# Product stage of a quantised feed-forward layer: up integers made in place before the gated ones, and three of eight products on GpSimd

### Which function is being tuned?

```python
def act_qdq(x):
    qmax = 2.0 ** (ACT_BITS - 1) - 1.0            # ACT_BITS = 16
    scale = jnp.maximum(jnp.max(jnp.abs(x)) / qmax, 1e-12)
    return jnp.clip(jnp.round(x / scale), -qmax - 1.0, qmax) * scale
...
x = act_qdq(x)
up = act_qdq(x @ lpbq_dequant(w_up).T)            # (2, 1024, 768)
gate = act_qdq(x @ lpbq_dequant(w_gate).T)
sig = fixed_qdq_u16(jax.nn.sigmoid(gate))
gate = act_qdq(gate * sig)
o = act_qdq(gate * up)
return o @ lpbq_dequant(w_down).T
```

### Which lines change?

The order of the two maxima is swapped: that of up is reduced over the partitions first, after the up values of the last quarter, and its scale is made before the rest of that quarter's gated values. ScalarE then writes the up integers over the up values themselves (16-bit for the first half of the features, 32-bit for the second), those of quarters 0 and 1 before the gated scale is known. GpSimd makes the products of the second half for quarters 0 to 2, as 32-bit integers; VectorE makes the other five and takes all eight maxima. The loops over the quarters are unrolled, and the rounding of the products is two instructions, one for each half.

```diff
@@ -53,7 +53,7 @@
 NOWHERE = 1 << 20
 GATHERS = (1, 1, 2, 4, 4, 4, 4, 3)
 AHEAD = 12
-MX, MG, MZ, MU, MP = 1, 2, 3, 4, 5
+MX, MG, MU, MZ, MP = 1, 2, 3, 4, 5
 CSC, K1, V1S, WRT_, WGT_, GMS = 1, 2, 3, 4, 5, 6
 
 
@@ -144,6 +144,7 @@
         self.scal_z = sem("scal_z")
         self.nzu_done = sem("nzu_done")
         self.p_done = sem("p_done")
+        self.pp_done = sem("pp_done")
         self.tq_p = sem("tq_p")
         self.no_done = sem("no_done")
         self.dn_ps = sem("dn_ps")
@@ -350,8 +351,10 @@
         HF = 3 * QB
         ng = part(TMP, 0, [P, 2, HF], I16)
         sig = TMP[:, :].rearrange("p (a b) -> p a b", a=2)[:, :, HF:2 * HF]
-        nz = part(TMP, 0, [P, 2, HF], I16)
-        nu = part(TMP, HF, [P, 2, HF], I16)
+        nz = [part(TMP, 0, [P, 2, HF], I16), part(TMP, HF, [P, 2, HF], I32)]
+        NU = [BIGU[:, :].bitcast(I16).rearrange("p (j n) -> p j n", j=FJ)[:, 0:3, :],
+              BIGU[:, :].bitcast(I32).rearrange("p (j n) -> p j n", j=FJ)[:, 3:6, :]]
+        PR = [GT[:, 0:3, :], BIGG[:, :].bitcast(I32).rearrange("p (j n) -> p j n", j=FJ)[:, 3:6, :]]
         y3 = part(TMP, 0, [P, 4, D])
 
 
@@ -462,6 +465,17 @@
             return p // TB * TB + (p + NEAR) % TB
 
 
+        def gated_int(q, h):
+            return nz[h][:, q % 2, :].rearrange("p (j n) -> p j n", j=3)
+
+        def up_int(q, h):
+            o = q * QB if h else 2 * q * QB
+            return NU[h][:, :, o:o + QB]
+
+        def product(eng, q, h):
+            return eng.tensor_tensor(PR[h][:, :, q * QB:(q + 1) * QB], gated_int(q, h), up_int(q, h), ALU.mult)
+
+
         s = Signals(sem)
         block = ctx.enter_context(nc.Block())
 
@@ -519,7 +533,8 @@
             sp.dma_start(WR, chunks(a["L1_ffn_w_red"])).then_inc(s.ld_late, 16)
 
             sp.wait_ge(s.ext_stored, 16)
-            sp.wait_ge(s.p_done, 2 + 2 * NQB)
+            sp.wait_ge(s.p_done, NQB + 1)
+            sp.wait_ge(s.pp_done, NQB - 1)
             for n in range(NEAR):
                 sp.dma_start(BN[:, NB - 1, n * HK:(n + 1) * HK].rearrange("p (h k) -> p h k", h=H),
                              bass.AP(tensor=ext_d.tensor, offset=n * P, ap=[[1, P], [EXT, H], [1, KEYS]])).then_inc(s.ld_near, 16)
@@ -646,8 +661,12 @@
             quantised(2, 0)
             quantised(2, 1)
             all_max(MG)
+            all_max(MU)
             all_max(MZ)
-            all_max(MU)
+            for q in range(NQB - 1):
+                pool.wait_ge(s.nzu_done, 2 * q + 2)
+                pool.wait_ge(s.p_done, q + 1)
+                product(pool, q, 1).then_inc(s.pp_done, 1)
             all_max(MP)
             pool.wait_ge(s.k1_sb, 1)
             K1B = K1T[:, :, :].rearrange("p c (b k) -> p c b k", b=NB)
@@ -822,16 +841,25 @@
             for g in range(3):
                 copy(FW[:, (6 + g) * 512:(7 + g) * 512], pb[g], s.wT_ps, 6 + g + 1, s.wT_sb)
             copy(CTXLT, pb[3][:, 0:2 * NB * KEYS].rearrange("p (c n) -> p c n", c=CH), s.ctxL_ps, 1, s.ctxL_sb)
+            def up_ints(q, h):
+                act.activation(up_int(q, h), UT_[:, 3 * h:3 * h + 3, q * QB:(q + 1) * QB], ACT.Copy, scale=sc[:, 17:18])
+
+            def gated_ints(q, h):
+                if q >= 2:
+                    act.wait_ge(s.pp_done if h else s.p_done, q - 1)
+                act.activation(gated_int(q, h), GT[:, 3 * h:3 * h + 3, q * QB:(q + 1) * QB], ACT.Copy,
+                               scale=sc[:, 15:16]).then_inc(s.nzu_done, 1)
+
+            act.wait_ge(s.scal_u, 1)
+            for q in range(2):
+                for h in range(2):
+                    up_ints(q, h)
             act.wait_ge(s.scal_z, 1)
-            with act.Fori(0, NQB) as q:
+            for q in range(NQB):
                 for h in range(2):
-                    act.wait_ge(s.p_done, 2 * q + h + 1)
-                    act.activation(nz[:, h, :].rearrange("p (j n) -> p j n", j=3),
-                                   GT[:, 3 * h:3 * h + 3, ds(q * QB, QB)], ACT.Copy, scale=sc[:, 15:16])
-                    act.wait_ge(s.scal_u, 1)
-                    act.activation(nu[:, h, :].rearrange("p (j n) -> p j n", j=3),
-                                   UT_[:, 3 * h:3 * h + 3, ds(q * QB, QB)], ACT.Copy,
-                                   scale=sc[:, 17:18]).then_inc(s.nzu_done, 1)
+                    if q >= 2:
+                        up_ints(q, h)
+                    gated_ints(q, h)
 
             copy(WRT, pb[6][0:G, 0:D], s.l1_ps, WRT_, s.wrT_sb)
             copy(WGNT[:, :], pb[6][0:G, D:D + E], s.l1_ps, WGT_, s.wgT_sb)
@@ -1188,41 +1216,55 @@
             c.enter(0, FJ - 2 + 4)
             gate_quarter(0, True)
             c.leave(1)
-            with dve.Fori(1, NQB) as q:
+            with dve.Fori(1, NQB - 1) as q:
                 c.enter(q - 1, FJ + 4)
                 gate_quarter(q)
-            c.leave(NQB - 1)
+            c.leave(NQB - 2)
+            q = NQB - 1
+            mark0 = rounded(q, 0)
+            largest_up(q, 0)
+            largest_up(q, 1)
             dve.wait_ge(s.um_ps, 2)
-            dve.wait_ge(s.dve_step, c.base)
-            dve.tensor_reduce(sc[:, 4:5], amZ[:, :], AX.X, ALU.max).then_inc(s.am_sb, 1)
-            dve.tensor_reduce(sc[:, 6:7], amU[:, :], AX.X, ALU.max).then_inc(s.am_sb, 1)
+            dve.wait_ge(s.dve_step, c.base + c.n)
+            dve.tensor_reduce(sc[:, 4:5], amU[:, :], AX.X, ALU.max).then_inc(s.am_sb, 1)
+            gated(q, 0, mark0)
+            dve.wait_ge(s.ar_sb, MU)
+            step_of(16, sc[:, 5:6], sc[:, 10:11])
+            dve.sem_inc(s.scal_u, 1)
+            mark1 = rounded(q, 1)
+            largest_gated(q, 0)
+            gated(q, 1, mark1)
+            largest_gated(q, 1)
+            dve.wait_ge(s.dve_step, c.base + c.n)
+            dve.tensor_reduce(sc[:, 6:7], amZ[:, :], AX.X, ALU.max).then_inc(s.am_sb, 1)
             dve.wait_ge(s.ar_sb, MZ)
-            dve.sem_inc(s.p_done, 2)
-            step_of(14, sc[:, 5:6], sc[:, 12:13])
+            step_of(14, sc[:, 7:8], sc[:, 12:13])
             dve.sem_inc(s.scal_z, 1)
-            dve.wait_ge(s.ar_sb, MU)
-            step_of(16, sc[:, 7:8], sc[:, 10:11])
-            dve.sem_inc(s.scal_u, 1)
             scalar(18, sc[:, 14:15], ALU.mult, sc[:, 16:17])
 
-            with dve.Fori(0, NQB) as q:
-                c.enter(q, 2)
-                for h in range(2):
-                    dve.wait_ge(s.nzu_done, 2 * q + h + 1)
-                    dve.tensor_tensor(GT[:, half(h), ds(q * QB, QB)], nz[:, h, :].rearrange("p (j n) -> p j n", j=3),
-                                      nu[:, h, :].rearrange("p (j n) -> p j n", j=3), ALU.mult).then_inc(s.p_done, 1)
-                for h in range(2):
-                    dve.wait_ge(s.p_done, 2 + 2 * q + h + 1)
-                    c.mark(dve.tensor_reduce(amP[:, ds(2 * q + h, 1)], GT[:, half(h), ds(q * QB, QB)], AX.XY, ALU.max,
-                                             apply_absolute_value=True))
-            c.leave(NQB)
-            dve.wait_ge(s.dve_step, c.base)
+            def largest_product(q, h, ready, n):
+                dve.wait_ge(ready, n)
+                c.mark(dve.tensor_reduce(amP[:, 2 * q + h:2 * q + h + 1], PR[h][:, :, q * QB:(q + 1) * QB], AX.XY, ALU.max,
+                                         apply_absolute_value=True))
+
+            for q in range(NQB):
+                dve.wait_ge(s.nzu_done, 2 * q + 1)
+                product(dve, q, 0).then_inc(s.p_done, 1)
+                largest_product(q, 0, s.p_done, q + 1)
+                if q:
+                    largest_product(q - 1, 1, s.pp_done, q)
+            dve.wait_ge(s.nzu_done, 2 * NQB)
+            product(dve, NQB - 1, 1).then_inc(s.p_done, 1)
+            largest_product(NQB - 1, 1, s.p_done, NQB + 1)
+            dve.wait_ge(s.dve_step, c.base + c.n)
             dve.tensor_reduce(sc[:, 8:9], amP[:, :], AX.X, ALU.max).then_inc(s.am_sb, 1)
             dve.wait_ge(s.ar_sb, MP)
             step_of(19, sc[:, 9:10], sc[:, 18:19])
             def product_steps(o, n):
-                b = GT[:, :, ds(o, n)]
-                dve.tensor_scalar(b, b, sc[:, 20:21], MAGIC, ALU.mult, ALU.add).then_inc(s.tq_p, 1)
+                for h in range(2):
+                    ins = dve.tensor_scalar(GT[:, half(h), ds(o, n)], PR[h][:, :, ds(o, n)], sc[:, 20:21], MAGIC,
+                                            ALU.mult, ALU.add)
+                ins.then_inc(s.tq_p, 1)
             for t in range(2):
                 product_steps(t * P, P)
             with dve.Fori(1, 2 * NQB) as q:
```

### What does the profiler show before the change?

One profiled execution on the slowest core, in us unless ns is written; L12 is line 12 of the kernel. 1 busy time (PEld: TensorE's weight loads), 2 busy tenths in 40 slices (PEclk: granted clock), 3 DMA queues, 4 the chain that ended last, 5 costly groups with the idle time before them and its releaser, 6 DMA issues.

```text
span 525.8 us, 7271 instructions
## 1 busy us (share of the span) xinstructions
PE 431.5 (82%) x2132; PEld 293.3 (56%) x2133; DVE 340.3 (65%) x741; ACT 252.2 (48%) x442; POOL 115.9 (22%) x135
## 2 busy tenths in 40 slices
PE   3797759999997102999999999999893599999992
PEld 3596634444444001888857766677561256766771
DVE  1849787436999699745566687665876335556452
ACT  2344345558984784601365666655652242342310
POOL 4423123400000000311086000100011535453122
PEclk9957569999998755899999999999996599999998
DMA  7900000000001004000199000000007221121000
GB/s 230 234 2 1 1 1 2 0 0 0 0 0 53 0 0 97 1 1 0 19 385 395 1 2 0 1 1 1 1 1 241 62 61 64 50 66 44 20 27 0
DMA packets 27385, 27.15 MB, mean 52 GB/s; under 512 B 11579, under 2 KB 23554, under 8 KB 27107
## 3 DMA queue, kind: packets, MB, share of 16 engines
q1 hardware_dynamic: 25155, 21.73, 13.1%
q0 software_dynamic: 2208, 5.14, 3.4%
HBM read 22.63 MB, written 5.15 MB: 53 GB/s over the span
## 4 chain that ended last, share of the span: by engine, by line
PE 59%; DVE 13%; issue 6%; ACT 6%; DVEq 1%; POOL 1%; DMA 1%; ACTq 0%; POOLq 0%
PE bank L1492 48%; PE bank L1732 4%; PE bank L1539 2%; PE bank L1926 2%; ACT big_u L726 2%; DVE big_g L1159 2%; PE bank L1750 1%; ACT tmp L832 1%; DVE amU L1171 1%; DVE amZ L1165 1%; DVE big_g L1212 1%; DVE mx L1307 1%; DVE big_g L1308 1%; ACT tmp L829 1%; DVE amP L1216 1%
## 5 line engine op out<-in xcount | busy, mean ns | idle before, releaser
L1492 PE MATMUL bank<-yT,ffn_w 128*128 x192 | 85.0, 605 | 4.0 <-ACT yT L726 2.8
L726 ACT ACTIVATE big_u<-bank 77x512 f32<-77x512 f32 (+3 forms) x102 | 57.1, 582 | 31.1 <-PE bank L1732 24.3
L1492 PEld LDWEIGHTS bank<-yT,ffn_w 128*128 128x128 f32 x192 | 37.1, 194 | 50.8 <-issue 49.4
L1492 PE MATMUL bank<-ffn_w,big_u 128*128 128x256 f32 x192 | 45.3, 397 | 6.9 <-ACT big_u L726 6.9
L1492 PEld LDWEIGHTS bank<-ffn_w,big_u 128*128 128x128 f32 x192 | 38.1, 200 | 12.7 <-ACT big_u L726 7.0
L1492 PE MATMUL bank<-big_g,yT 128*128 x92 | 44.3, 626 | 0.7 <-issue 0.7
L726 ACT ACTIVATE yT<-bank 128x256 f32<-128x256 f32 (+1 forms) x51 | 21.4, 467 | 46.4 <-PE bank L1539 32.4
L1492 PE MATMUL bank<-big_u,yT 128*128 x184 | 41.8, 380 | 1.6 <-DVE yT L1455 1.6
L1492 PE MATMUL bank<-k_blockdiag,big_g 128*128 128x308 f32 x128 | 40.1, 429 | 2.3 <-DVE big_g L1308 2.2
L891 ACT ACTIVATE big_g<-big_g 128x308 f32<-128x308 f32 x64 | 29.0, 456 | 25.9 <-DVE big_g L1308 25.4
L967 ACT ACTIVATE yT<-yT 128x512 f32<-128x512 f32 x23 | 14.5, 630 | 55.8 <-DVE yT L1451 55.8
(11 more groups left out here) (264 smaller groups left out, 808.1 us busy)
## 6 DMA issues: line engine op xcount, KB each, us to landing
big_g<-in_L_ffn_W SPq DMA_DIRECT2D x1, 4096.0 KB, 13.4
big_u<-in_L_ffn_W SPq DMA_DIRECT2D x1, 4096.0 KB, 25.0
x_rows<-in_x SPq DMA_DIRECT2D x2, 1024.0 KB, 7.3
ffn_w<-in_L_ffn_b SPq DMA_DIRECT2D x1, 2048.0 KB, 26.0
tmp<-bias_by_distance SPq DMA_DIRECT2D x2, 616.0 KB, 5.7
token_rows<-x_rows SPq DMA_DIRECT2D x1, 1032.0 KB, 7.3
tmp<-in_L_ffn_b SPq DMA_DIRECT2D x1, 1024.0 KB, 5.1
token_rows<-x_rows SPq DMA_DIRECT2D x1, 774.0 KB, 9.5
```

The lines of the kernel that those rows point to most:

```text
L726: act.activation(out_, in_, ACT.Copy, **k).then_inc(done, 1)
L1492: return pe.matmul(out_, lhsT=lhsT, rhs=rhs, start=first, stop=last)
```

### How long did it take before?

| what | value |
|---|---|
| median of 3 runs | 526.23 us (524.97 to 527.30) |
| profiled execution: its own time, its span | 527.87 us, 525.8 us |
| busy over the span: PE, DVE, ACT, POOL | 82%, 65%, 48%, 22% |
| busy from 174 to 207 us (33 us): PE, DVE, ACT, POOL | 1.19, 28.65, 24.95, 0.35 us |
| granted TensorE clock, 174 to 207 us | 0.54 |
| first matrix product of the down projection | 208.65 us |
| four TENSOR_SCALAR of L1008 at 58.67 us, GpSimd idle | 1.38 us |

### What was expected?

VectorE's products and maxima were taken to bound the product stage, and its end the kernel's: -5.2 -0.3 +1.3 +0.2 = -4.0 us, taken as -3.7 for a slightly later start, giving 522.5 us, range 518.5 to 527.5.

### Faster or slower?

About level: a run takes 0.45% less time than it did.

| | before | after |
|---|---|---|
| median, 20 runs each on the same chip | 527.11 us (524.88 to 528.00) | 524.80 us (522.68 to 525.73) |
| ratio, 95% interval | | 0.9955 (0.9943 to 0.9968) |
| profiled execution: its own time, its span | 527.87 us, 525.8 us | 522.68 us, 520.9 us |
| last quarter's first rounding of the sigmoid starts (common point) | 160.29 us | 157.47 us |
| from there to the first product | 17.28 us | 17.09 us |

The kernel is 2.3 us faster, 0.45%. The two spans differ by 4.9 us, but 2.8 of that lie ahead of the common point: the profiled execution of before had a mean granted TensorE clock of 0.87 up to 160 us, that of after, the fastest of its 20, had 0.90. So times are counted from that point. The final maximum comes 2.53 us earlier, the down projection 2.20 us and the end of the span 2.08 us (363.43 us from the point, 365.51 before).

A forecast was written before the change was run, and what follows sets the result against it.

The forecast's parts named there:

- the range: Whole kernel: predicted time between 518.5 and 527.5 us, around 522.5 us.
- Faster by over 0.5%: Whole kernel: outcome given chance 0.60, against 0.23 for within 0.5% and 0.17 for slower by over 0.5%.
- VectorE's chain of products and maxima sets the stage's end: Product stage: eight products and eight maxima of 1.75 and 1.74 us make 28 of its 31 us.
- three products are 5.2 us of it: Product stage: three products removed from VectorE save 5.2 us.
- First product 0.3 us earlier: Start of products: early up integers leave one ScalarE pass, mostly paid for by the up scale's steps; 0.3 us gained.
- VectorE held up by GpSimd for 1.3 us: Product stage: VectorE's next product waits 1.0 to 1.5 us for GpSimd's first, which has one maximum beside it; 1.3 summed.
- GpSimd's two other products hide beside two maxima each: Product stage: GpSimd's other two products, estimated 3 us each, should hide beside two maxima (3.5 us).
- The split of the rounding costs 0.2 us: Behind the product stage: rounding in two instructions delays the first down projection by about 0.2 us.
- the stage's end moves the kernel's end one for one: Product stage to kernel end: TensorE has nothing to do until the products' scale is known, so gains carry over fully.
- the forecast's sum of 4.0 us: Whole kernel: -5.2 -0.3 +1.3 +0.2 = -4.0 us, taken as -3.7 for a slightly later start.

### Why was the prediction nearly right, and where it was not?

The forecast was 3.7 us faster; 2.3 were measured, and the time of 524.8 us lies in the range. Faster by over 0.5%, the case that was given 0.60, was missed by little: it is 0.45%. The main cause of what was measured is that VectorE makes three products fewer, which cost it 5.2 us before, and of which 2.1 us are left in this kernel: with all eight products back on VectorE the stage from the first product to the final maximum took 27.76 us against 25.67, and the kernel 527.0 us, no faster than before.

- That VectorE's chain of products and maxima sets the stage's end, and that three products are 5.2 us of it: right. With all products on VectorE the sixteen instructions run without a gap.
- First product 0.3 us earlier, since the second scale's steps eat most of what the early up integers save: right, 0.19 us: from the last reduction of the gated maxima to the first product it takes 1.86 us less (3.27 against 5.13), and ahead of that reduction, where the up scale's steps now stand, 1.67 us more.
- VectorE held up by GpSimd for 1.3 us, once, while GpSimd's two other products hide beside two maxima each: this step failed, 3.12 us were lost. GpSimd's product takes 3.45 us, not 3.0. And it was taken to start when it may, while the first starts 2.4 us later: the trace has a change of configuration at 171.9, where the reduction of the gated maximum ends, and the product 6.8 us after it. So VectorE first waited 1.55 us for that product's result, a wait that the forecast did not have, and then lost 1.57 us to GpSimd's second product, which was to hide. With the reduction taken off GpSimd at that place, the first product started 0.15 us after it might, and the loss was of the kind that was forecast: one VectorE product took 3.51 us in place of 1.75, the two others that met GpSimd 1.85 and 1.84. The stage took 24.32 us, 1.35 less. The replacement for the reduction cost 1.05 us, so the whole kernel took 524.43 us, no measurable difference. The Trainium skill's page GPSIMD Engine Reference, section 2.1 "Instruction dispatch", says that the first call after new code is loaded costs about 6 us. The 6.8 us here are near that, but that code was loaded here is not shown: no DMA packet moved from 171.5 to 179 us.
- The split of the rounding costs 0.2 us ahead of the first down projection: right as said (from the first rounding to TensorE's start 1.80 us against 1.55), and wrong as the whole price. The rounding takes 10.79 us in place of 7.65, which puts off VectorE's first addition of a finished tile to the rows, and TensorE waited 1.34 us for a bank at its fifth tile. That the stage's end moves the kernel's end one for one failed there. With each rounding instruction walking two equal groups of tokens instead of three feature blocks, the rounding took 8.82 us, the wait was gone, and the kernel took 522.88 us, ratio to the kernel before 0.9924 against 0.9955.

The first loss, 1.8 us more than forecast, brings the forecast's sum of 4.0 us (of which it held back 0.3) to 2.2, near the 2.3 measured. That the wait behind the stage cost little more is luck. Against the kernel before it cost less than its 1.34 us, because TensorE's clock differed too:

```profile
213.00:214.00 1.00, 1.00 (x4) 0.73 (x3) 1.00 (x2) 1.00 (x2) 0.00 (x0) 0.50 0.00 0
214.00:215.00 1.00, 1.00 (x5) 0.85 (x4) 0.96 (x3) 1.00 (x2) 0.00 (x0) 0.82 0.00 0
...
222.23 0.48 DVE L1251 SCALAR_TENSOR_TENSOR x_rows<-bank,scalars,x_rows 128x256 f32 x1 [1.86 <-PE bank L1492]
```

This is the kernel before: two stretches (length, then busy us of PE, PEld, DVE, ACT and POOL, granted clock, DMA share, GB/s) and VectorE's fourth addition, which waited for TensorE's fourth tile. The kernel after:

```profile
206.00:207.00 1.00, 1.00 (x4) 0.82 (x3) 1.00 (x3) 1.00 (x2) 0.00 (x0) 0.50 0.00 0
207.00:208.00 1.00, 1.00 (x4) 0.84 (x4) 1.00 (x3) 1.00 (x2) 0.00 (x0) 0.74 0.00 0
```

Before, TensorE ran at half its clock (0.50) for over 5 us of its first four tiles and ended them 13.58 us after its start (222.23 - 208.65). After the change the clock rose 3.6 us after the start, but with the wait the fifth tile began after 13.88 us. So the wait took what the clock gave and 0.3 us more; without it, in the kernel whose rounding walks two equal groups, the four tiles ended after 12.94 us. Counted from the last quarter's first rounding of the sigmoid, where the two kernels still run alike, the launch ends 2.1 us earlier: 2.20 at TensorE's start, less 0.3 at the fifth tile, and what is left is below a quarter of a microsecond. Why the clock rose earlier in the changed kernel wasn't tried.

### What carries over to other kernels?

When work moves from a busy engine to an idle one, cost the moved instruction's start as well as its length: what the idle engine ran before, and which instructions of the busy engine cannot run beside it. Then follow the buffers' new shapes into the next stage, since an instruction split in two there can take back what the stage gave. Where a piece of the gain is missing, look for the first wait behind the stage that the kernel before did not have.

### What did the runs show of the hardware?

- VectorE's rounding of 128 x 768 32-bit elements took 738 ns over three blocks and 616 ns over two groups; 128 x 384 took 478 and 418. The slope of the first is (738 - 478) / 384 = 0.68 ns an element, of the second 0.52. The Trainium skill's Vector Engine (DVE) Microarchitecture Reference, section 5.1 "Performance modes", says that with two ports the first takes the larger half of an odd outermost count. By an estimate from that, two of three blocks on one port are 2/3 of the elements against 1/2, a ratio of 1.33; the slopes give 1.31. Float and integer input cost the same (478 and 470 ns).
- A GpSimd instruction and a VectorE instruction with two inputs in SBUF don't run side by side, in either order: VectorE's product took 3.51 us beside GpSimd's, GpSimd's took 4.38 when VectorE had begun first, and the partition reduction of the up maximum, begun 0.18 us after such a VectorE instruction, took 1.78 us where the next one took 0.35. One input is no safe sign: maxima ran beside GpSimd's products at 1.75 us, but in an earlier stage of the kernel before a VectorE TENSOR_SCALAR with one tensor input, begun 0.26 us into a GpSimd product of 2.77 us, took 2.66 us, and 0.41 with GpSimd idle. The Trainium skill's page SBUF — State Buffer, section "SBUF: two separate sides", calls this an exclusive lock that the first to start holds for its whole instruction; the trace agrees. The up maximum's reduction after the change, and the TENSOR_SCALAR before:

```profile
162.19 1.75 DVE L1187 SCALAR_TENSOR_TENSOR big_g<-tmp 128x1536 f32<-128x1536 f32 x1
162.37 1.78 POOL L645 PARTITION_ALL_REDUCE scalars<-scalars  x1 [45.83 <-DVE scalars L1229]
...
48.35 2.66 DVE L1008 TENSOR_SCALAR big_u<-x_rows,mv,rstd 128x256 f32<-128x256 f32 x1
```

- When TensorE's fifth tile starts did not depend on how fast its first four ran: from the first matrix product to the fifth tile it took 13.88 us after the change, 13.89 with all products on VectorE and 13.88 with the gated maximum's reduction taken off GpSimd, while the four tiles themselves took 12.53, 13.31 and 12.80 and the wait 1.34, 0.57 and 1.07. VectorE's additions set that time. The kernel with all products on VectorE, then the one with that reduction taken off GpSimd:

```profile
206.46 13.31 PE L1532 MATMUL bank<-ffn_w,big_u 128*128 128x256 f32 x48 [13.30 <-ACT big_u L741]
220.35 1.99 PE L1532 MATMUL bank<-ffn_w,big_u 128*128 128x256 f32 x8 [0.57 <-DVE x_rows L1291]
...
204.40 12.80 PE L1535 MATMUL bank<-ffn_w,big_u 128*128 128x256 f32 x48 [9.94 <-ACT big_u L744]
218.28 1.99 PE L1535 MATMUL bank<-ffn_w,big_u 128*128 128x256 f32 x8 [1.07 <-DVE x_rows L1294]
```
